# Layer 0 of a two-layer graph network: when PSUM ring buffers are filled, and in which order the slots stand

### What does this kernel compute?

```python
def _tp(x0, x1, y0, y1, w000, w011, w101, w110):
    out0 = (einsum('eu,ev,uvw->ew', x0, y0, w000)
            + INV_SQRT3 * einsum('euk,evk,uvw->ew', x1, y1, w110)) / sqrt(fan0)
    out1 = (einsum('eu,evk,uvw->ewk', x0, y1, w011)
            + einsum('euk,ev,uvw->ewk', x1, y0, w101)) / sqrt(fan1)
    return (out0, out1)
...
    xj0, xj1 = _split(node_features[col])
    m0, m1 = _tp(xj0, xj1, e0, e1, wm000, wm011, wm101, wm110)
    d0, d1 = _lin(xj0, xj1, lm0, lm1)
    msgs = _merge(m0 + d0, m1 + d1)
    agg = jax.ops.segment_sum(msgs, row, num_segments=N)
    a0, a1 = _split(agg)
    x0, x1 = _split(node_features)
    u0, u1 = _tp(x0, x1, a0, a1, wu000, wu011, wu101, wu110)
    ud0, ud1 = _lin(x0, x1, lu0, lu1)
    return node_features + _merge(u0 + ud0, u1 + ud1)
...
x = _layernorm(x + layer0(x, ...))
x = _layernorm(x + layer1(x, ...))
```

### Which lines change?

The order of the slots changes, from z x0 x0 x1 z x0 x0 x1 x1 in each nine to z x0 x1 x0 z x1 x0 x1 x0. The table FILL_AT puts the fill of a ring buffer two slots behind the product that used that buffer last: for the first nine slots the ring slots 0, 2, 4, 5, 7 are filled at 0, 0, 2, 4, 6, where each had been filled at its own slot. VectorE now waits explicitly, ahead of every product, until the accumulation that read its output buffer last is done; before, only x0 products had that wait. The contractions of the slots at two of the nine places move one slot earlier. Sums stand two slots apart, and most preparations stand one to three slots later. The store of x0 rows moves from the fifth to the seventh x0 slot (counted from 0).

```diff
@@ -37,16 +37,20 @@
 GROUPS = 8
 SLOTS = []
 for _g in range(0, GROUPS, 2):
-    SLOTS += [("z", _g), ("x0", 4 * _g), ("x0", 4 * _g + 2), ("x1", (_g, 0), (_g, 1)),
-              ("z", _g + 1), ("x0", 4 * _g + 4), ("x0", 4 * _g + 6), ("x1", (_g, 2), (_g + 1, 2)),
-              ("x1", (_g + 1, 0), (_g + 1, 1))]
+    SLOTS += [("z", _g), ("x0", 4 * _g), ("x1", (_g, 0), (_g, 1)), ("x0", 4 * _g + 2),
+              ("z", _g + 1), ("x1", (_g, 2), (_g + 1, 2)), ("x0", 4 * _g + 4),
+              ("x1", (_g + 1, 0), (_g + 1, 1)), ("x0", 4 * _g + 6)]
 NSLOT = len(SLOTS)
 RX0, RX1 = 4, 3
 
+X1_SLOTS = [_j for _j, _s in enumerate(SLOTS) if _s[0] == "x1"]
 X0_SLOTS = [_j for _j, _s in enumerate(SLOTS) if _s[0] == "x0"]
 RING_SLOTS = [_j for _j, _s in enumerate(SLOTS) if _s[0] != "x0"]
 NX0 = len(X0_SLOTS)
 assert NX0 % RX0 == 0 and len(RING_SLOTS) % 2 == 0
+
+FILL_AT = {_j: max(0, min(_j, RING_SLOTS[_n - 2] - (0 if _n >= 2 else NSLOT) + 2)) for _n, _j in enumerate(RING_SLOTS)}
+assert sorted(FILL_AT.values()) == list(FILL_AT.values())
 
 SRC_END, _n = {}, 0
 for _j in RING_SLOTS:
@@ -69,7 +73,7 @@
 _x0 = _x1 = 0
 for _j, _s in enumerate(SLOTS):
     _p, _base = _j % 9, _j - _j % 9
-    _at = _base + {1: 3, 2: 5, 3: 5, 5: 7, 6: 8, 7: 10, 8: 10}.get(_p, 0)
+    _at = _base + {1: 3, 2: 4, 3: 5, 5: 7, 6: 8, 7: 9, 8: 10}.get(_p, 0)
     if _s[0] == "x0":
         UNITS += [(_at, 0, _j, "w", _s[1] + _h, "x0", _x0 % RX0, _h) for _h in range(2)]
         X0_RING[_j] = _x0 % RX0
@@ -101,9 +105,12 @@
 NJOB = NPREP + NSUM
 
 
-SUM_AT = [4, 5, 6, 7]
-PREP_AT = [9, 13, 14, 15, 17, 18, 19, 20, 21, 22, 27, 28, 29, 30, 31, 32]
-LOW_AT = [11, 24]
+SUM_AT = [4, 6, 8, 10]
+PREP_AT = [12, 16, 17, 18, 19, 20, 21, 22, 23, 24, 28, 29, 30, 31, 32, 33]
+LOW_AT = [14, 26]
+
+X0_OUT = 7
+
 
 UPD_PARTS = 20
 
@@ -392,7 +399,7 @@
                 if more and s == 8:
                     hold(sp, eq_ready, b + 1)
                     load_rows(b + 1)
-                if more and s == 5:
+                if more and s == X0_OUT:
                     x0_store(b + 1, 1 - q)
                 if s == 7:
                     clear(sp, agg_r, b * n_agg, n_agg, 2 * V3, zeroed_agg, SPANS)
@@ -704,8 +711,9 @@
 
         def main(b, q, before=True, more=True):
             for j in range(NSLOT):
-                if j in RING_SLOTS:
-                    fill(b, q, j)
+                for r in RING_SLOTS:
+                    if FILL_AT[r] == j:
+                        fill(b, q, r)
                 for h in range(NSUM):
                     if before and SUM_AT[h] == j:
                         sums(b - 1, 1 - q, h)
@@ -766,7 +774,13 @@
             dve.tensor_tensor(parts_[64:128, q, :], small[0:64, 0:W], parts_[0:64, q, :], ALU.subtract).then_inc(in_low, 1)
 
         def multiply(b, q, j):
+            def free(slots, n):
+                at = slots.index(j)
+                last = used(b, LAST_UNIT[slots[at - n]])
+                dve.wait_ge(unit_done, last if at >= n else last - NU)
+
             if SLOTS[j][0] == "z":
+                free(Z_SLOT, 2)
                 of = ring[RING_SLOTS.index(j) % 2]
                 p = pz[:, SLOTS[j][1] % 2, :, :]
                 for i, by in enumerate((a1T, x1T)):
@@ -779,11 +793,11 @@
                 if s == 0:
                     dve.wait_ge(a0_ready, b + 1)
                 dve.wait_ge(ld_x0[s % RX0], (b * (NX0 // RX0) + s // RX0 + 1) * 32)
-                last = used(b, LAST_UNIT[X0_SLOTS[s - RX0]])
-                dve.wait_ge(unit_done, last if s >= RX0 else last - NU)
+                free(X0_SLOTS, RX0)
                 to, of = px0[:, X0_RING[j], :, :], sx0[:, s % RX0, :, :]
                 by = a0P[:, 0:W].unsqueeze(1).to_broadcast([128, 2, W])
             else:
+                free(X1_SLOTS, RX1)
                 dve.wait_ge(src_ready, b * NSRC + SRC_END[j] + 1)
                 to, of = px1[:, X1_RING[j], :, :], ring[RING_SLOTS.index(j) % 2][:, :, 0:W]
                 k0, k1 = SLOTS[j][1][1], SLOTS[j][2][1]
```

### What did one profiled run look like?

How to read it: one execution, slowest core, us unless ns; L and a number is a source line. 1 busy time by engine, 2 the same in 40 slices (tenths; PEclk the granted TensorE clock), 3 DMA queues, 4 the chain that set the end, 5 groups by cost and what they waited for, 6 DMA issues and landing times. The chain is left out here.

```text
span 5682.3 us, 93665 instructions
## 1 busy us (share of the span) xinstructions
PE 4926.9 (87%) x23998; PEld 2484.9 (44%) x23998; DVE 4152.1 (73%) x5976; ACT 1830.3 (32%) x4258; POOL 3780.0 (67%) x3465
## 2 busy tenths in 40 slices
PE   2889999999999999999999999996886999996776
PEld 1333333333333333333333333333554766674554
DVE  3777877788788778778877878885665666564777
ACT  1222222222222222222222222222554444443555
POOL 3577777777777777777777777762001888885555
PEclk9999999999999999999999999998998999998999
DMA  5956666666666656666666666666885666665886
GB/s 152 275 130 137 136 134 136 145 140 136 139 141 137 137 138 134 137 143 141 135 138 139 139 136 138 136 139 159 231 231 129 110 102 105 106 104 126 217 218 182
DMA packets 600882, 836.43 MB, mean 147 GB/s; under 512 B 233378, under 2 KB 525930, under 8 KB 600808
## 3 DMA queue, kind: packets, MB, share of 16 engines
q1 hardware_dynamic: 378920, 748.25, 53.0%
q0 software_dynamic: 214400, 84.80, 10.9%
q10 hardware_dynamic: 7488, 2.51, 0.2%
HBM read 656.26 MB, written 177.06 MB: 147 GB/s over the span
## 5 line engine op out<-in xcount | busy, mean ns | idle before, releaser
L527 POOL TENSOR_TENSOR pz<-pz 128x500 f32<-128x500 f32 x1200 | 1467.7, 1256 | 676.4 <-DVE pz L774 633.3
L693 PE MATMUL acc<-px,w_dir 128*64 128x500 f32 x5600 | 1587.6, 618 | 20.1 <-DVE px L791 20.1
L791 DVE TENSOR_TENSOR px<-ring,a1T 128x1000 f32<-128x1000 f32 x600 | 718.8, 1199 | 552.0 <-PE ring L680 541.4
L791 DVE TENSOR_TENSOR px<-sx,a0P 128x1000 f32<-128x1000 f32 x800 | 917.5, 1188 | 17.6 <-DMA sx<-x_rows 17.6
L774 DVE TENSOR_TENSOR pz<-ring,a1T 128x1500 f32<-128x1500 f32 x400 | 687.2, 1718 | 189.7 <-PE ring L672 189.7
L701 PE MATMUL acc<-pz,sel_w 128*64 128x500 f32 x2400 | 796.4, 598 | 5.7 <-POOL pz L527 5.1
L774 DVE TENSOR_TENSOR pz<-ring,x1T 128x1500 f32<-128x1500 f32 x400 | 684.0, 1710 | 0.0
L680 PE MATMUL ring<-stk,sel_x 96*64 96x500 bf16 x2400 | 659.4, 377 | 0.0
L693 PEld LDWEIGHTS acc<-px,w_dir 128*64 128x64 f32 x5600 | 409.8, 139 | 537.5 <-issue 329.9
L1491 POOL DMA_INDIRECT xg<-x,idst x200 | 256.2, 1281 | 540.2 <-DMA ef<-in_edge_attr_dram 439.6
L516 POOL DMA_INDIRECT upd<-osum,row x200 | 407.5, 2038 | 151.7 <-issue 105.2
(11 more groups left out here) (220 smaller groups left out, 7847.9 us busy)
## 6 DMA issues: line engine op xcount, KB each, us to landing
sx<-x_rows SPq DMA_DIRECT2D x1600, 250.0 KB
agg<-zero SPq DMA_DIRECT2D x50, 672.0 KB
al<-agg SPq DMA_DIRECT2D x50, 672.0 KB
shT<-unit_by_tile SPq DMA_DIRECT2D x150, 187.5 KB, 4.1
upd<-zero SPq DMA_DIRECT2D x20, 1400.0 KB
xn<-in_x_dram SPq DMA_DIRECT2D x50, 560.0 KB
un<-upd SPq DMA_DIRECT2D x50, 560.0 KB
x<-x1n SPq DMA_DIRECT2D x50, 560.0 KB
```

Source lines behind the costliest of these rows:

```text
L527: pool.tensor_tensor(p[:, k, :], p[:, k, :], p[:, 3 + k, :], ALU.add).then_inc(pool_done, 1)
L693: m = pe.matmul(acc0[at, 0:W], w_dir[:, n, :], (px0 if of == "x0" else px1)[:, i, h, :], start=(u in OPENS), stop=(u in CLOSES))
L791: dve.tensor_tensor(to, of, by, ALU.mult).then_inc(op_done, 1)
```

### How long did it take before?

| | before |
|---|---|
| device time, median of 3 (lowest, highest) | 5673.74 us (5672.8, 5678.09) |
| the profiled execution: its own time, span | 5684.19 us, 5682.3 us |
| mean granted clock of TensorE in it | 0.972 |
| TensorE busy, matmuls | 4926.9 us (87%) |
| VectorE busy | 4152.1 us (73%) |
| GpSimd busy | 3780.0 us (67%) |
| ScalarE busy | 1830.3 us (32%) |

### Did it help?

The kernel now needs 4.8% less time.

The changed kernel takes 5405.32 us (5402.81 to 5407.35); the kernel before, run beside it, 5675.89 us. The ratio is 0.9523, 95% interval 0.9507 to 0.954: 4.8% faster, 271 us less.

The account below looks back on a forecast made before the run. TensorE was taken to bound the loop, with ring-buffer handoffs. Per iteration, 3 us of idle time plus half of 1.6 us for slow matmuls, minus 0.5, gave 3.3 us x 48, about 160 us: 5510 us, between 5400 and 5650.

Parts of the forecast that it names:

- TensorE bounds the loop: Layer-0 loop: TensorE, busy 91% of it, sets the pace, needing 68 busy us of a 75 us iteration.
- most of VectorE's waiting is no gain: Layer-0 loop: of VectorE's 14.8 us of waits for fills an iteration, most would not come back as time.
- TensorE and VectorE wait for each other in turn: Layer-0 loop: the two hand two PSUM ring buffers back and forth; VectorE waits 14.8 us an iteration for fills.
- the sums' 2.3 us: Sums in four successive slots: TensorE waits 2.3 us an iteration for ScalarE's copies, counted within the 3 us expected back.
- The term that was mis-sized: TensorE's idle time in the layer-0 loop, 6.5 us an iteration: about half expected back, 3 us.
- The clock: Slow matmuls after the stall at the sums: cost about 1.6 us an iteration, half expected back.
- The price of finer interleaving: TensorE in the layer-0 loop: the new order breaks some pairs of overlapping matmuls, minus 0.5 us an iteration.
- VectorE's new waits on finished accumulations: Ahead of VectorE's products: they ask for what the matmul order already ensured, so priced at nothing.
- The slower side: TensorE blocks at 20 hoisted fills, 0.1 us each, nothing returns at the sums: 5774 us; slower by over 0.2%: 0.10.

### Why the time came out as it did, and what the prediction got right and wrong

**The main cause.** The layer-0 loop is bound by TensorE, whose work is 68.3 us a block of 500 edges. Before, a block took 74.9 us, as TensorE stood idle for 6.5 us of it; after, 68.9 us with 0.65 us idle. The loop's last vector product ends at 3,588 us instead of 3,865, 277 us sooner, and the kernel gained 271. (50 blocks at 5.9 us would be 296 us; outside the stretch that was measured, the blocks gained less.) The idle time was not spent on VectorE. It was spent ahead of the small jobs that share one PSUM bank: 151.7 of 155.7 us in a stretch of 1,800 us inside the loop, which is 24 blocks before and 26 after. The longest of these waits, 2.3 us a block ahead of the second sum, came from ScalarE: its copy of the first sum stood, in program order, behind a step that waited 4.2 us for a gather to land. Behind the stall the clock fell to the 1.2 GHz level (granted clock 0.50, for 3 to 4 us of a block), which cost about 1.0 us a block: with the small jobs alone at new places the busy time fell from 68.4 to 67.4 us.

The decisive evidence on that stall is the new slot order alone. It took 5690 us, no better than before: the other waits ahead of small jobs fell from 4.0 to 1.2 us a block, but the wait ahead of the second sum rose from 2.3 to 3.5 us and busy time by 1.7. With ScalarE's split of the gathered rows, which holds the wait for the gather, moved behind the copies of the first two sums, and nothing else changed, it took 5394 us. Moving the split in the kernel before was not tried, so what it gives without the new order is not known.

**How the parts work.** None is the cause by itself; each shortens TensorE's waits ahead of small jobs. With the small jobs' places, the fills or the order undone, these are 29.7, 45.8 and 63.0 us in that stretch, against 14.4 in the changed kernel. That they do it by putting work between a small job and the copy before it is read from the tables of slots. The small jobs' places alone gave 110 us; undone in the changed kernel they cost 26. The fills undone cost 70 us, the order with its contractions 134 us, 101 of which are the contractions' places: the old table has none in one slot and six in the next, the new one two and four. The parts overlap, so their prices depend on what else is in. The earlier fills without the other two were not tried.

**That TensorE bounds the loop and that most of VectorE's waiting is no gain** was right. VectorE's waits for fills fell from 14.6 to 2.9 us a block, a new wait of 5.9 us came, and with fills back at their own slots in the changed kernel VectorE waited 10.9 us for them while a block took only 1.5 us longer.

**That TensorE and VectorE wait for each other in turn** was wrong. TensorE's matmuls waited for VectorE 4.0 us in the whole stretch of 24 blocks, 0.2 us a block. The forecast saw the sums' 2.3 us and left the other 4 us of idle time without an owner, though the waits of the kernel before name it: other copies out of the same bank, and one operand from GpSimd.

**The term that was mis-sized** follows from that. Half of 6.5 us of idle time was expected back, 3 us; 5.8 us came. (The 6.5 us themselves were right: 0.09 x 75 is 6.75, the trace has 6.47.) The time forecast was 5510 us, with a range of 5400 to 5650; 5405 us lies inside by 5 us, which is owed to the width of the range and not to the sum.

**The clock.** A loss of 1.6 us a block behind the stall was read from eight matmuls that took 3.47 us for 1.90, and half of it was expected back, 0.8 us. The clock stood at 1.00 in the whole stretch after, so all of the loss came back, but it was about 1.0 us.

**The price of finer interleaving** was put at 0.5 us a block, for pairs of overlapping matmuls that it breaks. No run shows this term as a price of the order. At clock 1.00, TensorE is busy 67.4 us a block with only the small jobs moved, and 67.3 with the new order, old fills and the split moved; in the four kernels at that clock with two or all three parts of the change it is 68.2 to 68.4, the changed kernel 68.3. With the same number of matmuls and nearly the same sum of their durations, 0.9 us of overlap is lost, but which neighbours lose it was not isolated. So the sum was 5.8 + 1.0 - 0.9 = 5.9 us a block, against 3.3 forecast; the 0.9 is what is left over, not a term measured by itself.

**That VectorE's new waits on finished accumulations ask only what the order ensured** was wrong in fact: in the changed kernel VectorE waits 154.8 us in 26 blocks for accumulations that still read pz. Once fills run ahead, the output buffer is what stops VectorE. It can have cost little, as TensorE is 99% busy.

**The slower side** needed TensorE to block at the hoisted fills. By the page of the kernel after, its matmuls waited 5.0 us for VectorE ahead of the fills of all 50 blocks (2.6 and 2.4), 0.1 us a block, where 0.1 us for each of 20 fills had been put.

### What carries over to other kernels?

When the bounding engine is idle, add up its own waits by tile until they cover its idle time; waits of the other engines said little about the gain here. Look at what stands ahead of a short copy in its engine's program: a wait on a far transfer there stalls everyone who needs the copy, and moving that wait behind it can be worth as much as a new schedule. Where slots of work hide the round trip of a shared buffer, even slots mattered more here than early fills (101 us against 70, each undone), and the gains of several ways to hide one wait did not add up.

### What did the runs show of the hardware?

With the slot order alone, the granted clock stood at 0.50 for 6 us of a 75 us block, behind a gap of 3.5 us without a matmul; in the kernel before it did for 3 to 4 us, behind a gap of 2.6 us. TensorE's idle time in the trace therefore understates what the stall cost: with the order alone idle time fell by 1.6 us a block against before, but busy time rose by 1.7 and the time was the same. The other surprise is a transfer that hides another: a gather issued behind a scatter covered that scatter's landing. When the gather was moved ahead in the kernel before, GpSimd waited 98.4 us in 24 blocks for the landing instead of 2.0, and the kernel became 0.6% slower.
